# Language-model block on eight cores: w2 converted by GpSimd alone, two transposes moved into the last scores, and another order in the feed-forward

**Profiler page.** One profiled execution on the slowest core, in us unless ns is written; L12 is line 12 of the kernel. 1 busy time (PEld: TensorE's weight loads), 2 busy tenths in 40 slices (PEclk: granted clock), 3 DMA queues, 4 the chain that ended last, 5 costly groups with the idle time before them and its releaser, 6 DMA issues.

```text
span 313.3 us, 6173 instructions; the slowest of 8 cores (307.9 to 313.3 us)
## 1 busy us (share of the span) xinstructions
PE 278.7 (89%) x2251; PEld 126.1 (40%) x2258; DVE 260.8 (83%) x389; ACT 243.2 (78%) x452; POOL 109.8 (35%) x176
## 2 busy tenths in 40 slices
PE   4669899999999999999999999999998973785985
PEld 4258745633333333433233344343235431244542
DVE  2664388988999999999998899888885799999690
ACT  2357547588999899999999996787886997997352
POOL 6747400011010533468850003440540475334110
PEclk9979999999999999999999999999999999697899
DMA  3994737253311331233143302010150000000001
GB/s 99 133 135 147 269 103 168 60 150 94 95 38 60 94 90 33 71 94 121 58 150 94 87 10 69 5 35 2 36 236 0 1 1 0 2 0 0 33 37 66
DMA packets 15158, 23.31 MB, mean 74 GB/s; under 512 B 3384, under 2 KB 10392, under 8 KB 14872
## 3 DMA queue, kind: packets, MB, share of 16 engines
q0 software_dynamic: 3600, 12.85, 15.9%
q1 hardware_dynamic: 11528, 10.07, 11.1%
HBM read 19.50 MB, written 3.34 MB: 73 GB/s over the span
## 4 chain that ended last, share of the span: by engine, by line
PE 57%; DVE 22%; DMA 6%; issue 6%; ACT 5%; POOL 2%; SPq 0%; ACTq 0%; DVEq 0%; POOLq 0%
PE banks L1167 18%; PE banks L1135 18%; PE banks L1007 4%; DVE unit_max L735 4%; DMA h<-in_W,idx 3%; PE banks L1050 3%; DVE work L1572 2%; DVE work L1562 2%; DVE f_ymx L1578 2%; PE banks L1151 2%; DMA max_dram<-max_turned 2%; PE banks L1658 2%; DVE work L1493 2%; ACT probs L897 2%; PE banks L1023 2%
## 5 line engine op out<-in xcount | busy, mean ns | idle before, releaser
L735 DVE TENSOR_REDUCE unit_max<-banks 128x1 f32<-128x1024 f32 x128 | 148.4, 1214 | 9.9 <-PE banks L1135 9.1
L897 ACT ACTIVATE probs<-banks 128x512 f32<-128x512 f32 x256 | 138.1, 603 | 15.5 <-PE banks L1151 13.5
L1167 PE MATMUL banks<-probs,v 128*32 128x256 f32 x1024 | 81.6, 391 | 0.7 <-ACT o L903 0.5
L1151 PE MATMUL banks<-q,k 50*128 50x512 f16 x256 | 76.9, 382 | 2.4 <-DMA q<-max_dram 1.0
L1135 PE MATMUL banks<-k,q 48*128 48x512 f16 x256 | 77.2, 381 | 0.6 <-DVE k L412 0.2
L1167 PEld LDWEIGHTS banks<-probs,v 128*32 128x32 f32 x1024 | 20.3, 108 | 42.8 <-ACT probs L897 27.9
L1135 PEld LDWEIGHTS banks<-k,q 48*128 48x128 f16 x256 | 14.7, 94 | 48.3 <-DVE unit_max L735 31.5
L1151 PEld LDWEIGHTS banks<-q,k 50*128 50x128 f16 x256 | 17.3, 93 | 12.1 <-ACT probs L897 4.3
L1409 PE MATMUL banks<-w1q,xq_t 128*128 128x512 bf16 x62 | 16.4, 418 | 4.2 <-ACT xq_t L1423 4.1
L1007 PE MATMUL banks<-x_own_t,wq_sb 128*128 128x128 f32 x128 | 18.3, 286 | 0.0
L1007 PEld LDWEIGHTS banks<-x_own_t,wq_sb 128*128 128x128 f32 x128 | 15.5, 191 | 5.8 <-ACT probs L897 3.7
(11 more groups left out here) (185 smaller groups left out, 430.0 us busy)
## 6 DMA issues: line engine op xcount, KB each, us to landing
work<-in_w1t POOLq DMA_DIRECT2D x8, 512.0 KB, 6.3
work<-in_w2t POOLq DMA_DIRECT2D x8, 512.0 KB, 5.3
q_dram<-w2q SPq DMA_DIRECT2D x24, 64.0 KB
q<-q_dram SPq DMA_DIRECT2D x14, 96.0 KB
k<-k_dram SPq DMA_DIRECT2D x4, 288.0 KB, 5.9
wo_sb<-in_wo POOLq DMA_DIRECT2D x2, 512.0 KB, 4.8
b_sb<-in_b POOLq DMA_DIRECT2D x2, 512.0 KB, 4.9
ln_g_sb<-in_ln_g SPq DMA_DIRECT2D x1, 1024.0 KB, 4.9
```

What stands on the lines that cost most here:

```text
L735: dve.tensor_reduce(unit_max[:, s % 2, c:c + 1], banks[:, bank:bank + 2, :], AXY, ALU.max).then_inc(S.s1_read, 1)
L897: act.activation(probs[:, k % SLOTS, x], score_bank(use_at["item", k, x]), ACT.Exp).then_inc(S.exp, 1)
L1151: pe.matmul(score_bank(use), k6[rows, g, kt * P:(kt + 1) * P], q6[rows, half, g * TILE_HEADS:(g + 1) * TILE_HEADS, :], start=True, stop=Tr ...
L1167: last = pe.matmul(banks[j * VW:(j + 1) * VW, PV_BANK, 0:HQ], v[:, kt, g, :], probs[:, k % SLOTS, x, jt, :], start=(kt == 0), stop=(kt == ...
```

**Timings so far.**

| | us |
|---|---|
| median of three runs | 318.49 (317.63 to 319.3) |
| profiled execution: its own time | 315.18 |
| its span on the slowest core | 313.3 |
| cores' spans | 307.9 to 313.3 |
| busy: PE / DVE / ACT / POOL | 278.7 / 260.8 / 243.2 / 109.8 |
| DVE busy in 250 to 260, 260 to 270, 270 to 280, 280 to 290 us | 9.76, 9.89, 9.90, 9.89 |
| PE busy in the same stretches | 7.94, 3.26, 9.42, 5.84 |
| granted clock of PE in the same stretches | 1.00, 0.78, 0.88, 0.80 |
| GpSimd on one piece of w1, three operations | 1.11, 1.04, 1.04 |
| one unit maximum on DVE while GpSimd converts w1 | 1.21 |
| GpSimd rounds w2 | from 188.14 to 211.5 |
| its next work (a root for the first tile) | 222.45 |

**Task.**

```python
h = W_eff[x]                                    # 4 x 1024 tokens, rows of 512
h = h + attention(layernorm(h), Wq, Wk, Wv, Wo) # 32 heads of 16, 8 key/value heads
x2 = layernorm(h)

def act_quant(x):   # per row
    scale = 127.0 / clip(max(abs(x)), 1e-5);  return clip(round(x * scale), -128, 127) / scale
def weight_quant(w):
    scale = 1.0 / clip(mean(abs(w)), 1e-5);   return clip(round(w * scale), -1, 1) / scale
def bitlinear158(x, w, b):
    return act_quant(rms_norm(x)) @ weight_quant(w).T + b

g = layer_norm(gelu(silu(bitlinear158(x2, w1, b1))), ln_g, ln_b)   # 512 -> 2048
out = h + bitlinear158(g, w2, b2)                                  # 2048 -> 512
```

**Change tried.** GpSimd converts w2 as it does w1, three operations a piece, from step 94 on at every second step; VectorE's clips go, and it waits once for all pieces ahead of the feed-forward. VectorE's work on the first two tiles of x2 stands in two steps, 115 and 116, where it stood in eight. The transposes `xt 0` and `xt 1` stand in steps 127 and 128; they stood in step 129 and behind the last normalising. Ten `busy` blocks where there were six, the last in bank 1. The finishes stand at the end of VectorE's order.

```diff
-CONVERT_STEPS = [33, 41, 49, 57, 60, 65, 68, 73]
-ROUND_FIRST, ROUND_SLACK = 95, (2, 5, 6, 7)
-W2_CLIPS_EARLY = 4
+CONVERT_STEPS = [[33, 41, 49, 57, 60, 65, 68, 73], [94 + 2 * c for c in range(W_CHUNKS)]]
...
+            def convert(w, c, k):
+                piece = W1_ORDER[c]
+                pool.wait_ge(S.mean, w + 1)
+                pool.wait_ge(S.s2, 2 * k)
+                if w == 1 and c == 0:
+                    for m in range(QM):
+                        pool.wait_ge(S.q_st[m][QH - 1], 3 * 16)
+                link(pool.tensor_scalar(chunk[piece], chunk[piece], col(w_scale, w), ROUND, ALU.mult, ALU.add))
+                link(pool.tensor_scalar(chunk[piece], chunk[piece], ROUND + 1.0, ROUND - 1.0, ALU.min, ALU.max))
+                pool.tensor_scalar(quantised(w, piece), chunk[piece], -ROUND, 1.0, ALU.add,
+                                   ALU.mult).then_inc(S.converted[w], 1)
...
-                for c in pieces_at(k, W2_ROUND_STEPS):
-                    pool.wait_ge(S.mean, 2)
-                    pool.wait_ge(S.s2, 2 * k)
-                    piece = W1_ORDER[c]
-                    pool.tensor_scalar(chunk[piece], chunk[piece], col(w_scale, 1), ROUND, ALU.mult,
-                                       ALU.add).then_inc(S.rounded, 1)
+                for w, steps in enumerate(CONVERT_STEPS):
+                    for c in pieces_at(k, steps):
+                        convert(w, c, k)
...
-            def clip_w2(piece):
-                dve.wait_ge(S.rounded, W_CHUNKS)
-                link(dve.tensor_scalar(quantised(1, piece), chunk[piece], ROUND, 1.0, ALU.subtract, ALU.min))
-                dve.tensor_scalar(quantised(1, piece), quantised(1, piece), -1.0, None,
-                                  ALU.max).then_inc(S.clipped[1], 1)
...
-                for c in pieces_at(k, W2_CLIP_STEPS):
-                    clip_w2(c)
...
+            dve.wait_ge(S.converted[1], W_CHUNKS)
             for kind, t in stages(FFN_VECTOR):
...
-RINGS = {..., "busy": (7,)}
+RINGS = {..., "busy": (7,) * 9 + (1,)}
...
-EARLY_TENSOR = {STEPS + 1: "xt 0"}
+EARLY_TENSOR = {STEPS - 1: "xt 0", STEPS: "xt 1"}
-EARLY_VECTOR = {STEPS - 13: "stats_h1 0, stats_h1 1",
-                STEPS - 12: "norm_x2 0",
-                STEPS - 11: "max_x2 0",
-                STEPS - 10: "scale_x2 0",
-                STEPS - 9: "norm_x2 1",
-                STEPS - 8: "max_x2 1",
-                STEPS - 7: "scale_x2 1",
-                STEPS - 5: "quantise_x2 0, quantise_x2 1"}
+EARLY_VECTOR = {STEPS - 13: "stats_h1 0, stats_h1 1, norm_x2 0, norm_x2 1, max_x2 0, max_x2 1",
+                STEPS - 12: "scale_x2 0, quantise_x2 0, scale_x2 1, quantise_x2 1"}
-FFN_TENSOR = ("xt 1, u 0, at 2, u 1, wo 2, at 3, u 2, u 3, wo 3, busy 0, xt 2, u 4, u 5, busy 1, xt 3, u 6, "
-              "u 7, busy 2, busy 3, yt 0, busy 4, busy 5, f2 0, yt 1, yt 2, f2 1, yt 3, f2 2, yt 4, f2 3, yt 5, f2 4, f2 5, yt 6, yt 7, f2 6, f2 7")
+FFN_TENSOR = ("u 0, at 2, u 1, wo 2, u 2, at 3, u 3, wo 3, xt 2, busy 0, busy 1, u 4, u 5, busy 2, busy 3, "
+              "busy 4, xt 3, busy 5, u 6, u 7, busy 6, busy 7, busy 8, yt 0, busy 9, yt 1, yt 2, f2 0, "
+              "f2 1, yt 3, f2 2, yt 4, f2 3, f2 4, yt 5, f2 5, yt 6, yt 7, f2 6, f2 7")
-FFN_SCALAR = ("copy_xq_t 0, copy_xq_t 1, copy_at 2, silu 0, silu 1, gelu 0, copy_at 3, gelu 1, square_g 0, "
-              "silu 2, square_g 1, silu 3, gelu 2, copy_xq_t 2, gelu 3, square_g 2, square_g 3, square_y 0, "
...
+FFN_SCALAR = ("copy_xq_t 0, copy_at 2, silu 0, copy_xq_t 1, silu 1, gelu 0, square_g 0, copy_at 3, gelu 1, "
+              "square_g 1, silu 2, silu 3, copy_xq_t 2, gelu 2, square_g 2, gelu 3, square_g 3, silu 4, "
+              "square_y 0, silu 5, square_y 1, gelu 4, copy_xq_t 3, square_g 4, gelu 5, square_y 2, "
...
-FFN_VECTOR = ("dequantise_u 0, dequantise_u 1, clip_w2 4, residual 2, stats_h1 2, dequantise_u 2, norm_x2 2, "
-              "clip_w2 5, dequantise_u 3, max_x2 2, scale_x2 2, clip_w2 6, residual 3, quantise_x2 2, stats_h1 3, "
-              "clip_w2 7, centre_g 0, "
...
-              "scale_y 2, finish 0, round_y 4, centre_g 7, scale_g 6, round_y 5, scale_g 7, max_y 6, finish 1, "
-              "max_y 7, scale_y 3, round_y 6, finish 2, round_y 7, finish 3")
+FFN_VECTOR = ("dequantise_u 0, dequantise_u 1, residual 2, stats_h1 2, dequantise_u 2, norm_x2 2, "
+              "max_x2 2, dequantise_u 3, scale_x2 2, quantise_x2 2, residual 3, centre_g 0, stats_h1 3, "
...
+              "round_y 3, max_y 5, centre_g 6, scale_y 2, round_y 4, scale_g 6, centre_g 7, scale_g 7, "
+              "round_y 5, max_y 6, max_y 7, scale_y 3, round_y 6, finish 0, round_y 7, finish 1, finish 2, "
+              "finish 3")
```

More of the change, by code:

```diff
@@ L120, in item_of @@
     return 2 * k + x if k >= ALONE_AT else 2 * (k // 2 * 2 + 1 - x) + k % 2
-def piece_steps(first, slack):
-    return [k for k in range(first, STEPS) if k % TB in slack][:W_CHUNKS]
 def pieces_at(k, steps):
     return [c for c, step in enumerate(steps) if step == k]
-W2_CLIP_STEPS = [STEPS - LEAD + 2 * c for c in range(W2_CLIPS_EARLY)]
-W2_ROUND_STEPS = piece_steps(ROUND_FIRST, ROUND_SLACK)
 def after_abs(k, late=0):
@@ L243, in attention_semaphores @@
     S.mean = sem("mean_ready")
-    S.rounded = sem("weights_rounded")
-    S.clipped = [sem("w1_clipped"), sem("w2_clipped")]
+    S.converted = [sem("w1_converted"), sem("w2_converted")]
     return S
@@ L590, in load_later @@
                     if kind == "w2":
-                        pool.wait_ge(S.clipped[0], n + 1)
+                        pool.wait_ge(S.converted[0], n + 1)
                     else:
@@ L608, in _ @@
                         load_later(kind, i)
-                for c in pieces_at(k, CONVERT_STEPS):
-                    piece = W1_ORDER[c]
-                    pool.wait_ge(S.mean, 1)
-                    pool.wait_ge(S.s2, 2 * k)
[L614 to L617, removed]
-                for c in pieces_at(k, W2_ROUND_STEPS):
-                    pool.wait_ge(S.mean, 2)
-                    pool.wait_ge(S.s2, 2 * k)
-                    piece = W1_ORDER[c]
-                    pool.tensor_scalar(chunk[piece], chunk[piece], col(w_scale, 1), ROUND, ALU.mult,
-                                       ALU.add).then_inc(S.rounded, 1)
+                for w, steps in enumerate(CONVERT_STEPS):
+                    for c in pieces_at(k, steps):
+                        convert(w, c, k)
                 for kind, i in beside_at(k + LEAD):
@@ L768, in early_residual @@
                 dve.tensor_tensor(to, beside_bank("out", i), to, ALU.add).then_inc(F.h1_early, 1)
-            def clip_w2(piece):
-                dve.wait_ge(S.rounded, W_CHUNKS)
-                link(dve.tensor_scalar(quantised(1, piece), chunk[piece], ROUND, 1.0, ALU.subtract, ALU.min))
-                dve.tensor_scalar(quantised(1, piece), quantised(1, piece), -1.0, None,
-                                  ALU.max).then_inc(S.clipped[1], 1)
-            ffn = {**vector_stages(dve), "clip_w2": clip_w2}
+            ffn = vector_stages(dve)
             for k in range(-LEAD, STEPS + DRAIN):
@@ L1261, in ffn_semaphores @@
     return S
-RINGS = {"at": (5, 6), "wo": (7, 4), "xt": (3, 2), "u": (0, 1, 2, 3), "yt": (4, 6), "f2": (2, 3, 0, 1), "busy": (7,)}
+RINGS = {"at": (5, 6), "wo": (7, 4), "xt": (3, 2), "u": (0, 1, 2, 3), "yt": (4, 6), "f2": (2, 3, 0, 1), "busy": (7,) * 9 + (1,)}
 BANKS_OF = {"yt": 2}
@@ L1304, in read_of @@
             "yt": (S.yq_t, 2 * t + n + 1), "f2": (S.f_o, t + 1)}[kind]
-EARLY_TENSOR = {STEPS + 1: "xt 0"}
+EARLY_TENSOR = {STEPS - 1: "xt 0", STEPS: "xt 1"}
 EARLY_SCALAR = {}
-EARLY_VECTOR = {STEPS - 13: "stats_h1 0, stats_h1 1",
-                STEPS - 12: "norm_x2 0",
-                STEPS - 11: "max_x2 0",
-                STEPS - 10: "scale_x2 0",
-                STEPS - 9: "norm_x2 1",
-                STEPS - 8: "max_x2 1",
-                STEPS - 7: "scale_x2 1",
-                STEPS - 5: "quantise_x2 0, quantise_x2 1"}
-FFN_TENSOR = ("xt 1, u 0, at 2, u 1, wo 2, at 3, u 2, u 3, wo 3, busy 0, xt 2, u 4, u 5, busy 1, xt 3, u 6, "
-              "u 7, busy 2, busy 3, yt 0, busy 4, busy 5, f2 0, yt 1, yt 2, f2 1, yt 3, f2 2, yt 4, f2 3, yt 5, f2 4, f2 5, yt 6, yt 7, f2 6, f2 7")
-FFN_SCALAR = ("copy_xq_t 0, copy_xq_t 1, copy_at 2, silu 0, silu 1, gelu 0, copy_at 3, gelu 1, square_g 0, "
[5 rows of a table removed]
-FFN_VECTOR = ("dequantise_u 0, dequantise_u 1, clip_w2 4, residual 2, stats_h1 2, dequantise_u 2, norm_x2 2, "
[8 rows of a table removed]
-FFN_POOL = ("rstd_h1 0, rms_x2 0, rstd_h1 1, add_b2 0, rms_x2 1, add_b2 1, rstd_h1 2, rms_x2 2, add_b2 2, "
-            "rstd_g 0, rstd_h1 3, rms_x2 3, add_b2 3, rstd_g 1, rms_y 0, rstd_g 2, rms_y 1, rstd_g 3, "
-            "rms_y 2, rms_y 3")
+EARLY_VECTOR = {STEPS - 13: "stats_h1 0, stats_h1 1, norm_x2 0, norm_x2 1, max_x2 0, max_x2 1",
[4 more added lines that the diff above has]
```

(5 more changed lines are left out.)

**Predicted.** VectorE was taken to set the pace behind the attention; savings of 5.4 to 5.9 us, less 1.5 to 2 us given back, left about 3.9 us of 318.5: 314.6 us, range 312.6 to 317.2 us.

**Effect.** New time over old: 1.013, so slower.

The changed kernel took 321.31 us (median of four runs, 319.83 to 322.14) beside 318.06 us of the kernel before: the ratio is 1.013, with an interval from 1.008 to 1.018. All ratios and intervals here compare fast runs alone, so they are not the quotients of the medians. The changed kernel is slower, where 314.6 us was forecast. The profiled execution took 319.83 us, the span of its slowest core was 318.0 us.

A forecast was written before the change was run, and what follows sets the result against it.

The forecast's parts named there:

- The step that failed: Behind the attention: projections start 0.3 to 0.8 us later, so the second residual, bound by its 3.60 us product, about 0.8 us late.
- GpSimd converts w2 in time: In the attention: eight pieces at 3.2 us, 26 us, from near 187 to near 216 us, ahead of GpSimd's work at 222 us.
- The conversion costs the attention nothing: In the attention: no charge for GpSimd's w2 conversion, since its conversion of w1 left the unit maxima at 1.21 us.
- The clips are worth 3.2 us: VectorE behind the attention: three w2 clips on the path, 3.2 us; some 1.5 to 2 remain once VectorE is continuous again.
- The transposes push the last normalising by about 1 us: End of attention on TensorE: two transposes among the last weighings push the last weighing and the normalising by about 1 us.
- The late finishes remove 3.9 us: Near VectorE's end: 2.4 us of waits go and two finishes, 1.5 us, leave the path ahead of the last rounding.
- 1.5 to 2 us are given back at the end: Kernel's end: products and transposes nearly fill TensorE, and the last scale may wait for ScalarE's squares; costs 1.5 to 2 us.
- The forecast of the other side: Pushed weighing and four more fillers delay first products and third and fourth tiles, VectorE stalls: 320.5 us; slower given 0.06.

**Why the prediction was wrong.**

The main cause of the slower time is one stage in ScalarE's new order. The copy of the second tile's transposes out of bank 2 stands behind the first silu; the second product of the first tile writes to bank 2, so TensorE stood idle for 3.7 us on every core, and on six of the eight it ran the next matmuls at a lower granted clock, which put the second residual another 1.4 to 2.7 us later. With this copy alone moved back behind the first one, the changed kernel took 312.03 us, 0.983 (0.975 to 0.991) of the kernel before; with this copy alone made late in the kernel before, that one took 322.87 us, 1.016 (1.007 to 1.025) of it.

- The step that failed: "The projections start 0.3 to 0.8 us later, so the second residual, bound by its 3.60 us product, comes about 0.8 us late." It followed only the first product behind the last normalising of the attention's outputs. The second residual came 5.2 us late on the median core: 1.1 us for the last normalising and 4.1 us for the stretch behind it (16.36 to 20.43 us). The step asks when each product's data is ready, and not when its bank is released; the first tile's second product reads nothing of the second tile and waits for its copy all the same. The same step also called the second residual bound by TensorE's product. In the kernel before it was not: it began 1.0 us after the product's end, behind one of VectorE's clips, and with the clips taken away alone it came 0.9 us earlier. With the late copy moved forward and all else as changed, it came 0.35 us earlier than before, counted from VectorE's last turning of the score maxima (32.76 against 33.11 us), where 0.8 us late was forecast.
- GpSimd converts w2 in time: held. Its three operations took 3.2 us a piece, the eight pieces 28.1 us, about the stretch that the forecast gave them (187 to 216 us), and on the slowest core it was done at 221.6 us, ahead of its next work at 227.2 us.
- The conversion costs the attention nothing: missed, by little. One small operation of VectorE took 0.97 us instead of 0.17 us in the same place in all kernels with the conversion, and the last three turnings of the maxima took 36.65 us instead of 36.24 us: 0.4 us. The unit maxima stayed at 1.21 us, as forecast; they read PSUM, the small operation reads SBUF twice.
- The clips are worth 3.2 us, and 1.5 to 2 us of them remain behind the delay by the transposes: the 3.2 us were too high. With the conversion alone, and so without that delay, the first centring (the start of the feed-forward's layer norm) came 1.9 us earlier, since VectorE then waited 4.0 us instead of 1.6 us at the two residuals, and the end of the kernel came 0.8 us earlier, both from the last normalising on; in that run the whole kernel took 315.90 us beside 317.42 us, 0.996 (0.992 to 1.001). Of the 1.1 us between them, 0.77 us became a wait for a root of GpSimd and 0.3 us a longer wait at the first finish.
- The transposes push the last normalising by about 1 us: held, 1.1 us. With the copy in place their position makes no difference that can be measured: 0.983 with them moved, 0.984 with them back.
- The late finishes remove 3.9 us, and 1.5 to 2 us are given back at the end: the net of 1.9 to 2.4 us was too low. From the second residual to the end the changed kernel needs 3.3 us less than before (56.65 to 53.40 us; 54.02 us when it was repeated), and with conversion and copy equal the new order is worth 3.1 us (56.76 against 53.63 us), fillers included. The waits that the forecast named are gone: the first finish and the scale of the third tile follow at once. But the 1.96 us at the first finish were one core's; on the eight cores of the kernel before they were 0.45 to 2.39 us, 0.9 us in the median. What the place of the finishes alone is worth was not isolated.
- The forecast of the other side named 320.5 us by the pushed weighing and the fillers. The time was near the measured one, the mechanism was not: both are in the kernel that took 312.03 us.

Taken together, everything in the change but that copy is worth 5.4 us (317.42 to 312.03 us), where 3.9 us were forecast; the interval, 0.975 to 0.991, is about 3 to 8 us and holds both, and the median core gained 4.2 us (310.6 to 306.4 us). What stays open: with the transposes put back and the copy left late, the kernel took 317.82 us, 1.003 of before, while the changed kernel took 1.013 and 1.010 in two sessions. The median core explains at most 1.2 us of these 2.5 to 3.3 us (spans of 312.2 against 312.7 and 313.4 us). Put the other way, the late copy cost 6.1 us in the kernel before, 5.3 us with the transposes back (312.49 to 317.82 us) and 7.7 us in the changed kernel (312.03 to 319.75 us, from two sessions). The slowest core decides the time, and in the changed kernel's profiled execution the cores reached the last turning of the maxima between 215.2 and 225.4 us; of these 10.2 us, 9.7 us were there at the fourth of the sixteen turnings (82.5 and 92.2 us), in work that the diff does not touch, and their cause stays open.

**What to carry to other kernels.**

When stages change places in one engine's fixed order, follow two kinds of waits for each: who reads what it writes, and who reuses what it releases. A stage that only empties a PSUM bank is as urgent as the next writer of that bank, however late its own result is needed. The profile names such a wait by the tile that the releaser writes ("ACT xq_t"), so where the named data was not needed by the waiting instruction, look for the buffer that its releaser had read; and if a change loses time, try the smallest piece of its order first, since a good change may hide behind it.

**What the runs showed of the hardware.**

A wait of 3.7 us on TensorE cost more than itself: behind it eight matmuls took 3.46 us instead of 1.89 us on one core of the changed kernel, run again, at granted clocks of 0.61 and 0.54. On two of the eight cores in the changed kernel's profiled execution the same wait was followed by 1.89 us at the full clock, and the second residual came 18.8 us behind the last normalising there, but 20.2 to 21.5 us on the other six.

VectorE's small operation on the maxima, with both its inputs in SBUF, took 0.97 us where it otherwise takes 0.17 us, and ended with the GpSimd operation that had begun just before it. Both rows are from one core of the changed kernel, VectorE's and GpSimd's timelines:

```profile
190.40 0.17 DVE L734 TENSOR_SCALAR max_parts<-unit_max 128x8 f16<-128x8 f32 x1
190.60 0.97 DVE L735 SCALAR_TENSOR_TENSOR max_parts<-unit_max,max_parts 128x8 f16<-128x8 f32 x1
```

```profile
190.52 1.04 POOL L603 TENSOR_SCALAR w2q<-work 128x1024 bf16<-128x1024 f32 x1
```

The Trainium skill (SBUF — State Buffer, section "SBUF: two separate sides") calls the port pair that VectorE and GpSimd share an exclusive lock, held for a whole instruction, which an operation of VectorE with two SBUF inputs needs as well when the GpSimd operation reads SBUF. The trace agrees: 190.60 + 0.97 us is 191.57 us, and 190.52 + 1.04 us is 191.56 us.
